# First attention layer of a graph network: a step's messages stay in PSUM, and VectorE clips and weighs them there in one operation

## The chip, the cores and the metric

One core of one Trainium2 chip runs the whole program: a graph network of two attention layers over 6,250 nodes and 206,250 edges. The metric is the device time of one execution in microseconds (us). The kernel before takes 4,619.69 us (median of three runs, 4,619.41 to 4,623.14). The engines go by the names of the profile: PE is TensorE (its sequencer and weight loads are PEq and PEld), DVE is VectorE, ACT is ScalarE, POOL is GpSimd, SP is SyncE, whose queue issues transfers.

## The reference

The first layer is a GATv2 layer with 4 heads of 32 channels, the second a GAT layer with 8 heads of 16. Only the first one's scores concern the change:

```
xl = (x @ Wl + bl).reshape(n, HEADS, C)
xr = (x @ Wr + br).reshape(n, HEADS, C)
ee = (eattr @ We).reshape(-1, HEADS, C)
msg = xl[src_a] + xr[dst_a] + ee
score = jnp.einsum('ehc,hc->eh', jax.nn.leaky_relu(msg, NEG_SLOPE), att)
smax = jax.ops.segment_max(score, dst_a, num_segments=n)
ex = jnp.exp(score - smax[dst_a])
denom = jax.ops.segment_sum(ex, dst_a, num_segments=n)
alpha = ex / (denom[dst_a] + 1e-16)
out = jax.ops.segment_sum(alpha[:, :, None] * xl[src_a], dst_a, num_segments=n)
```

The edges are sorted by destination. The kernel splits the leaky ReLU: slope 0.2 times the message is linear, so its part of the score is made once per node and rides along as a 33rd column of each head; the other part is 0.8 times the positive part of the message, times `att`. A score is then the sum over 33 columns of a head.

## The kernel before, in words

Both layers run through the function `edges`, and each takes about 2.1 ms. A **step** handles one group of 384 edges (three tiles of 128) against one window of 128 destination nodes; five steps make a **batch**; there are 590 steps, 118 batches, for 538 groups. Each engine goes through its own queue in order, and semaphores count finished steps. Call n the number of a step, q = n mod 5 its place in the batch, c the batch before and cc the batch before that.

**GpSimd** gathers the source rows of a group with three indirect DMAs (L907) into a ring of 16 groups; `landed` (L914) counts groups that are in.

**ScalarE** makes the one-hot matrices that send edges to nodes (L991, L998), takes their transposes from PSUM to SBUF (L1009), and clips a step's messages (`relu`, L1014).

**TensorE**, in its step n, does in this order: `messages(n+2)` (L1091 and L1093, the sum of edge term and destination term into one of three PSUM banks, `msg`), `turn_hot(n+3)` (three transposes, L1068), `sums` of step n of batch cc, which is step n-10 (L1133). At q = 1 it does `turn_scores(c)` (L1103) ahead of all this, for which all five steps of c must be scored; behind the sums stand small matmuls for the running maximum (L1108 to L1120).

**VectorE**, in its step n, does in this order: `add_rows(n+1)` (L1204: message from PSUM plus gathered row, written to an SBUF tile `mes`, of which there are three); `add_sums` of step n-10 (L1343, which waits for TensorE's sums of the same step n); at q = 1, 2, 3 a part of the maximum's chain; `weigh(n)` (L1211: times `att`); at some q the scans and more of the chain; `reduce(n)` (L1217: the score, counted by `scored`); and `weigh_rows` (L1331: rows times probabilities) where a batch's probabilities are there.

What holds TensorE back from a message bank is this wait in `messages(g)`, where the bank's former user is step g-3:

```
if b.some_before or q >= RING:
    pe.wait_ge(msg_added, g + 1 - RING)
```

`msg_added` is counted by `add_rows`. With `RING` = 3 and the order above, TensorE's step n needs `add_rows(n-1)`, which VectorE does at the head of its step n-2.

SP loads the edges' features (L956 after a step's messages, L960 after its sums).

Of the kernel before, what the change touches and what calls it, by code (L numbers as in the profile page):

```python
# [23 lines left out]
ALU = mybir.AluOpType  # L24
# [757 lines left out]
def edges(nc, kit, io, t, lay):  # L782
# [11 lines left out]
    with ExitStack() as ctx:  # L794
# [19 lines left out]
        hotT = [sb(f"hotT{i}", [P, GS * P], F32 if edge else BF16) for i in range(RING)]  # L814
        if edge:
            attrT = [sb(f"attrT{i}", [P, GE]) for i in range(NG)]
            mes = [sb(f"mes{i}", [P, GS * H, R]) for i in range(RING)]
        else:

            parts = sb("parts", [P, WINDOWS, 3, H], BF16)  # L820
            rest = sb("rest", [P, 2, WINDOWS, H])
            split = sem("split")
# [28 lines left out]
        if edge:  # L851
            attrs_in = [sem(f"attrs_in{i}") for i in range(NG)]
            vals_in = [sem(f"vals_in{i}") for i in range(RING)]
            relu_made, weighted, padded = sem("relu_made"), sem("weighted"), sem("padded")
        else:
            joined = sem("joined")
        turned, scanned, ends_made = sem("turned"), sem("scanned"), sem("ends_made")
# [109 lines left out]
        @block.scalar  # L967
        def _(act):
            def stage(b):

                if b.reuses:
                    act.wait_ge(hot_made, (b.no - RING + 1) * NG)
                act.activation(place[b.slot][:, :], t.rel_k[:, bass.ds(b.no * G, G)], ACT.Copy, scale=-1.0).then_inc(staged, 1)

            def chain_resets(c):

                if c.some_before:
                    act.wait_ge(chained, 2 * c.no)
                act.activation(chain_r[0:1, 0, :, 1:G + 1], bc(t.rsum_f[0:1, bass.ds(c.no * G, G)].unsqueeze(1), 1, H, G), ACT.Copy)
                act.activation(chain_r[0:1, 1, :, G:0:-1], bc(t.rsum_b[0:1, bass.ds(c.no * G, G)].unsqueeze(1), 1, H, G),  # L980
                               ACT.Copy).then_inc(resets_kept, 1)

            def off_nodes(b, q):

                if q == 0:
                    act.wait_ge(staged, b.no + 1)
                if b.reuses:
                    act.wait_ge(agg_made, (b.no - RING) * NG + q + 1)
                for j in range(GS):
                    s = q * GS + j  # L990
                    ins = act.activation(hot[b.slot][:, s, :], t.iota[:, :], ACT.Abs, bias=place[b.slot][:, s:s + 1])  # L991
                ins.then_inc(off_made, 1)

            def one_hot(b, q):

                act.wait_ge(off_made, b.no * NG + q + 1)
                part = hot[b.slot][:, q * GS:(q + 1) * GS, :]
                act.activation(part, part, ACT.Relu, scale=-1.0, bias=t.ones[:, 0:1]).then_inc(hot_made, 1)  # L998

            def keep_turned(b, q):  # L1000
                g = b.no * NG + q
                act.wait_ge(hot_turned, g + 1)
                if b.some_before or q >= RING:
                    act.wait_ge(msg_made, g + 1 - RING)
                if q == 0:
                    if b.reuses:
                        act.wait_ge(fac_made, b.no - RING + 1)
                    act.activation(hot0[b.slot][:, :], hotT_ps[:, 0:1], ACT.Copy)
                act.activation(hotT[step_slot(b, q)][:, :], hotT_ps[:, 0:GS * P], ACT.Copy).then_inc(hotT_made, 1)  # L1009

            def relu(b, q):
                act.wait_ge(msg_added, b.no * NG + q + 1)
                part = mes[step_slot(b, q)][:, :, 0:C]
                act.activation(part, part, ACT.Relu).then_inc(relu_made, 1)  # L1014

            def probabilities(c):
                act.wait_ge(dif_made, c.no + 1)
                if c.some_before:
                    act.wait_ge(val_made, c.no * NG)
                act.activation(prob[:, 0:HG], dif[:, :, :].rearrange("p g h -> p (g h)"), ACT.Exp).then_inc(prob_made, 1)  # L1020

                act.activation(val[c.slot][:, :, 0:RW].rearrange("p g (h r) -> p g h r", r=R)[:, :, :, C], dif[:, :, :],
                               ACT.Exp).then_inc(prob_kept, 1)

            def factor(c):

                act.wait_ge(inits_taken, c.no + 1)
                if c.some_before:
                    act.wait_ge(rescaled, c.no)
                act.activation(fac[:, :], fac_in[:, :], ACT.Exp, scale=hot0[c.slot][:, 0:1]).then_inc(fac_made, 1)  # L1030

            def batch(b):
                c = behind(b, 1)
                if b.after(2).exists():
                    stage(b.after(2))
                if c:
                    chain_resets(c)
                for q in range(NG):
                    later(b, q, 4, off_nodes)
                    later(b, q, 3, keep_turned)  # L1040
                    later(b, q, 4, one_hot)
                    if edge:
                        later(b, q, 1, relu)
                    if q == 3 and c:
                        probabilities(c)
                        factor(c)

            stage(Batch(0, 0, 0))
            stage(Batch(1, 1, 0))
            act.wait_ge(prepared, PREPARED)  # L1050
            for q in range(4):
                off_nodes(FIRST, q)
                one_hot(FIRST, q)
                if q < 3:
                    keep_turned(FIRST, q)
            if edge:
                relu(FIRST, 0)
            run(act, batch, 1)

        @block.tensor  # L1060
        def _(pe):
# [9 lines left out]
            def messages(b, q):  # L1071

                g = b.no * NG + q
                win = window(g)
                pe.wait_ge(hotT_made, g + 1)
                if edge:
                    pe.wait_ge(attrs_in[q], (b.no + 1) * 16)
                    if b.some_before or q >= RING:
                        pe.wait_ge(msg_added, g + 1 - RING)
                elif q == 0 and b.reuses:  # L1080
                    pe.wait_ge(msg_added, b.no - RING + 1)
                if edge:
                    dst = lay.dst_table[:, bass.ds(win * DW, DW)]
                else:
                    dst = parts[:, :, :, :].rearrange("p w k h -> p (w k h)")[:, bass.ds(win * 3 * H, 3 * H)]
                turned_hot = hotT[step_slot(b, q)]
                for j in range(GS):
                    s = q * GS + j
                    if edge:
                        out = msg[step_slot(b, q)][:, j * RW:(j + 1) * RW]  # L1090
                        pe.matmul(out, attrT[q][:, j * P:(j + 1) * P], t.we[:, :, :].rearrange("k h r -> k (h r)"),  # L1091
                                  start=True, stop=False)
                        ins = pe.matmul(out, turned_hot[:, j * P:(j + 1) * P], dst, start=False, stop=True)  # L1093
                    else:
                        ins = pe.matmul(msg[b.slot][:, s * 3 * H:(s + 1) * 3 * H], turned_hot[:, j * P:(j + 1) * P], dst, start=True, stop=True)
                ins.then_inc(msg_made, 1)
# [68 lines left out]
        def _(dve):  # L1165
            dve.memset(t.acc[:, :], 0.0).then_inc(prepared, 1)
            if edge:
# [2 lines left out]
                dve.wait_ge(padded, NG)  # L1170
                for u in range(NG):
                    dve.memset(attrT[u][DE:DE + 1, :], 1.0).then_inc(prepared, 1)  # L1172
            dve.wait_ge(prepared, PREPARED)
            if not edge:
                table = lay.dst_table[:, :].rearrange("p (w h) -> p w h", h=H)
# [20 lines left out]
            def add_rows(b, q):  # L1196
# [2 lines left out]
                need = needed(g)  # L1199
                dve.wait_ge(msg_made, g + 1)  # L1200
                dve.wait_ge(landed, need)
                if b.some_before or q >= RING:
                    dve.wait_ge(scored, g + 1 - RING)
                dve.tensor_tensor(mes[step_slot(b, q)][:, :, :].rearrange("p a r -> p (a r)"), msg[step_slot(b, q)][:, 0:GS * RW],  # L1204
                                  rows_of(need), ALU.add).then_inc(msg_added, 1)

            def weigh(b, q):

                dve.wait_ge(relu_made, b.no * NG + q + 1)
                part = mes[step_slot(b, q)][:, :, :].rearrange("p (g h) r -> p g (h r)", g=GS)  # L1210
                dve.tensor_tensor(part, part, bc(t.att08[:, :, :].rearrange("p h r -> p (h r)").unsqueeze(1), P, GS, RW), ALU.mult).then_inc(weighted, 1)  # L1211

            def reduce(b, q):
                dve.wait_ge(weighted, b.no * NG + q + 1)
                if b.reuses and q == 0:
                    dve.wait_ge(dif_made, b.no - RING + 1)
                dve.tensor_reduce(score[b.slot][:, :, q * GS:(q + 1) * GS].rearrange("p h g -> p g h"),  # L1217
                                  mes[step_slot(b, q)][:, :, :].rearrange("p (g h) r -> p g h r", h=H), AX, ALU.add).then_inc(scored, 1)

            def scores_gat(b):  # L1220

# [653 lines left out]
```

## Time and profile before

| | |
|---|---|
| median of three runs | 4,619.69 us |
| the profiled execution, its own time | 4,619.09 us |
| its span (first to last instruction) | 4,617.0 us |
| busy share of the span: PE, DVE, ACT, POOL | 73%, 71%, 63%, 69% |
| mean granted TensorE clock | 0.854 |

The span has five parts: preparation (to 105 us), the first layer's edge stage (to about 2,220 us), merging and normalising (to 2,330 us), the second layer's edge stage (to about 4,500 us) and its merge. The shares above mix them; the rows further down are taken from one stage each. A busy matmul engine counts the modelled duration of a matmul and not only its columns.

### The profile page before, as it was taken

How to read it: one execution, taken by the hardware profiler on the slowest of the kernel's cores; microseconds unless marked ns; L12 is line 12 of the kernel's file. 1: busy time of each engine (PE TensorE's matmuls, PEld its weight loads, DVE VectorE, ACT ScalarE, POOL GpSimd, SP SyncE). 2: the span in 40 equal slices, each digit the busy share in tenths (PEclk: the TensorE clock that was granted, in tenths of full speed). 3: DMA queues.
4: the chain of work that ended last, by engine and by line, in shares of the span. 5: the costliest groups of instructions: out<-in, count | busy, mean ns of one | idle time of the engine just before them, and what ended most of it. 6: DMA issues, size and time to landing. Idle time of an engine off the chain costs nothing. (4 is left out here: it accounts for less than half of the span.)

```text
span 4617.0 us, 106679 instructions
## 1 busy us (share of the span) xinstructions
PE 3391.8 (73%) x22438; PEld 2917.8 (63%) x22439; DVE 3285.6 (71%) x9988; ACT 2894.0 (63%) x8364; POOL 3184.8 (69%) x3424
## 2 busy tenths in 40 slices
PE   6899898989889998998535666666666666666672
PEld 4788787878778887887414555555555555555551
DVE  4788888888888888888864555555556555555557
ACT  3877777777777777777115666666666666666660
POOL 1777777777777777777004777777777777777771
PEclk8999999999999999999656777777777777777765
DMA  4444444444444444444122222222222222222223
GB/s 98 113 110 111 108 112 109 109 109 111 108 111 109 112 109 111 109 112 106 30 80 71 60 59 59 59 60 59 59 60 60 59 60 60 59 59 59 59 59 88
DMA packets 447392, 387.12 MB, mean 84 GB/s; under 512 B 308051, under 2 KB 388918, under 8 KB 447194
## 3 DMA queue, kind: packets, MB, share of 16 engines
q0 software_dynamic: 108048, 239.12, 22.9%
q1 hardware_dynamic: 338426, 143.04, 12.3%
q10 hardware_dynamic: 720, 3.21, 0.2%
q14 instruction: 183, 1.50, 0.1%
q8 instruction: 15, 0.25, 0.0%
HBM read 370.93 MB, written 14.15 MB: 83 GB/s over the span
## 5 line engine op out<-in xcount | busy, mean ns | idle before, releaser
L907 POOL DMA_INDIRECT gatv_rows<-table,gatv_idx x1614 | 1578.2, 978 | 483.3 <-issue 449.8
L907 POOL DMA_INDIRECT gat_rows<-table,gat_idx x1614 | 1532.7, 950 | 483.0 <-issue 442.6
L1091 PE MATMUL gatv_msg<-we,gatv_attrT 128*128 128x132 f32 x3540 | 744.4, 292 | 105.3 <-ACT gatv_hotT L1009 68.2
L1133 PE MATMUL gatv_agg<-gatv_val,gatv_hot 128*128 128x201 f32 x3540 | 708.2, 336 | 11.0 <-DVE acc L1343 10.4
L1133 PE MATMUL gat_agg<-gat_val,gat_hot 128*128 128x144 f32 x3540 | 703.3, 349 | 1.8 <-DVE acc L1343 1.8
L1093 PE MATMUL gatv_msg<-xr,gatv_hotT 128*128 x3540 | 691.8, 277 | 0.0
L1091 PEld LDWEIGHTS gatv_msg<-we,gatv_attrT 128*128 128x128 f32 x3540 | 536.8, 190 | 189.5 <-ACT gatv_hotT L1009 84.9
L1133 PEld LDWEIGHTS gat_agg<-gat_val,gat_hot 128*128 128x128 f32 x3540 | 635.5, 248 | 5.1 <-issue 2.4
L1009 ACT ACTIVATE gat_hotT<-gat_hotT_ps 128x384 bf16<-128x384 f32 x590 | 283.5, 481 | 565.8 <-PE gat_hotT_ps L1068 564.1
L991 ACT ACTIVATE gat_hot<-iota,gat_place 128x128 f32<-128x128 f32 x1770 | 577.5, 390 | 69.7 <-PE gat_agg L1133 59.0
L1014 ACT ACTIVATE gatv_mes<-gatv_mes 128x384 f32<-128x384 f32 x590 | 308.2, 522 | 481.8 <-DVE gatv_mes L1204 455.3
L1133 PEld LDWEIGHTS gatv_agg<-gatv_val,gatv_hot 128*128 128x128 f32 x3540 | 584.5, 191 | 19.4 <-issue 17.7
L991 ACT ACTIVATE gatv_hot<-iota,gatv_place 128x128 f32<-128x128 f32 x1770 | 574.6, 387 | 17.3 <-DVE gatv_attrT L1172 14.4
L1093 PEld LDWEIGHTS gatv_msg<-xr,gatv_hotT 128*128 128x128 f32 x3540 | 539.3, 191 | 0.0
L1204 DVE TENSOR_TENSOR gatv_mes<-gatv_msg,gatv_rows 128x396 f32<-128x396 f32 x590 | 334.1, 566 | 273.4 <-issue 201.7
L1068 PE MATMUL gat_hotT_ps<-ident,gat_hot 128*128 128x128 f32 x1770 | 407.0, 352 | 41.3 <-ACT gat_hot L998 23.4
L1233 DVE TENSOR_TENSOR gat_raw<-gat_raw,gat_rows 128x24 f32<-128x24 f32 x590 | 118.5, 201 | 435.9 <-POOLq L914 253.4
L1103 PE MATMUL gat_mx<-ident,gat_score 128*120 128x128 f32 x118 | 48.8, 414 | 497.3 <-DVE gat_score L1238 497.3
L1343 DVE TENSOR_TENSOR acc<-gat_agg,acc 128x144 f32 x590 | 181.6, 308 | 297.4 <-PE gat_agg L1133 281.2
L998 ACT ACTIVATE gat_hot<-gat_hot,ones 128x384 f32<-128x384 f32 x590 | 357.7, 606 | 0.1
L998 ACT ACTIVATE gatv_hot<-gatv_hot,ones 128x384 f32<-128x384 f32 x590 | 356.8, 605 | 0.1
L1103 PEld LDWEIGHTS gat_mx<-ident,gat_score 128*120 128x120 f32 x118 | 19.8, 168 | 522.0 <-issue 522.0
(286 smaller groups left out, 6122.7 us busy)
## 6 DMA issues: line engine op xcount, KB each, us to landing
gatv_attrT<-in_attrT SPq DMA_DIRECT2D x590, 96.0 KB
gatv_val<-in_attr SPq DMA_DIRECT2D x590, 96.0 KB
gatv_rows<-table,gatv_idx POOLq DMA_INDIRECT x1614
gat_rows<-table,gat_idx POOLq DMA_INDIRECT x1614
gat_res<-resets_r SPq DMA_DIRECT2D x118, 60.5 KB
gatv_res<-resets_r SPq DMA_DIRECT2D x118, 30.2 KB
table<-gatp_stage SPq DMA_DIRECT2D x7, 476.0 KB, 3.1
gatm_own<-table POOLq DMA_DIRECT2D x7, 476.0 KB, 4.2
```

The costliest lines, as they stand in the source:

```text
L907: pool.indirect_dma_start(rows[:, at:at + RW], None, lay.table, bass.IndirectOffsetOnAxis(idx[slot // HALF][:, slot % HALF * GS + j:slot % ...
L991: ins = act.activation(hot[b.slot][:, s, :], t.iota[:, :], ACT.Abs, bias=place[b.slot][:, s:s + 1])
L998: act.activation(part, part, ACT.Relu, scale=-1.0, bias=t.ones[:, 0:1]).then_inc(hot_made, 1)
L1009: act.activation(hotT[step_slot(b, q)][:, :], hotT_ps[:, 0:GS * P], ACT.Copy).then_inc(hotT_made, 1)
L1014: act.activation(part, part, ACT.Relu).then_inc(relu_made, 1)
L1068: ins = pe.transpose(hotT_ps[:, j * P:(j + 1) * P], hot[b.slot][:, q * GS + j, :], t.ident[:, :])
L1091: pe.matmul(out, attrT[q][:, j * P:(j + 1) * P], t.we[:, :, :].rearrange("k h r -> k (h r)"), start=True, stop=False)
L1093: ins = pe.matmul(out, turned_hot[:, j * P:(j + 1) * P], dst, start=False, stop=True)
L1133: ins = pe.matmul(agg[q % 2][:, 0:VW], hot[c.slot][:, s, :], val[c.slot][:, s, :], start=j == 0, stop=j == GS - 1)
L1204: dve.tensor_tensor(mes[step_slot(b, q)][:, :, :].rearrange("p a r -> p (a r)"), msg[step_slot(b, q)][:, 0:GS * RW], rows_of(need), ALU.ad ...
L1233: dve.tensor_tensor(part, part, rows_of(need).rearrange("p (g h r) -> p g h r", h=H, r=R)[:, :, :, C], ALU.add).then_inc(joined, 1)
L1343: dve.tensor_tensor(a, agg[q % 2][:, 0:VW], a, ALU.add).then_inc(added, 1)
```

## The change

The tiles `mes` go. `add_rows` writes its sum back into the PSUM bank that it reads. ScalarE's `relu` goes. `weigh` takes the maximum with zero and multiplies by 0.8 `att` in one `scalar_tensor_tensor`, in place in PSUM, over the 32 channels of each head alone (the 33rd column stays as it is); its second operand is `wide_att`, an SBUF tile of 128 x 384 into which `att` is spread once ahead of the stage. `reduce` reads PSUM. A message bank is now in use until `reduce` is done, so TensorE's wait for it is on `scored`, with the same count as before.

```diff
-            mes = [sb(f"mes{i}", [P, GS * H, R]) for i in range(RING)]
+            wide_att = sb("wide_att", [P, GS * H, C])
...
-            def relu(b, q):
-                act.wait_ge(msg_added, b.no * NG + q + 1)
-                part = mes[step_slot(b, q)][:, :, 0:C]
-                act.activation(part, part, ACT.Relu).then_inc(relu_made, 1)
...
                     if b.some_before or q >= RING:
-                        pe.wait_ge(msg_added, g + 1 - RING)
+                        pe.wait_ge(scored, g + 1 - RING)
...
+                dve.tensor_copy(wide_att[:, :, :].rearrange("p (g h) c -> p g h c", h=H),
+                                bc(t.att08[:, :, 0:C].unsqueeze(1), P, GS, H, C)).then_inc(spread_att, 1)
+                dve.wait_ge(spread_att, 1)
...
-                if b.some_before or q >= RING:
-                    dve.wait_ge(scored, g + 1 - RING)
-                dve.tensor_tensor(mes[step_slot(b, q)][:, :, :].rearrange("p a r -> p (a r)"), msg[step_slot(b, q)][:, 0:GS * RW],
-                                  rows_of(need), ALU.add).then_inc(msg_added, 1)
+                part = msg[step_slot(b, q)][:, 0:GS * RW]
+                dve.tensor_tensor(part, part, rows_of(need), ALU.add).then_inc(msg_added, 1)
...
-                dve.wait_ge(relu_made, b.no * NG + q + 1)
-                part = mes[step_slot(b, q)][:, :, :].rearrange("p (g h) r -> p g (h r)", g=GS)
-                dve.tensor_tensor(part, part, bc(t.att08[:, :, :].rearrange("p h r -> p (h r)").unsqueeze(1), P, GS, RW), ALU.mult).then_inc(weighted, 1)
+                dve.wait_ge(msg_added, b.no * NG + q + 1)
+                part = messages_of(b, q)[:, :, 0:C]
+                dve.scalar_tensor_tensor(part, part, 0.0, wide_att[:, :, :], ALU.max, ALU.mult).then_inc(weighted, 1)
...
                 dve.tensor_reduce(score[b.slot][:, :, q * GS:(q + 1) * GS].rearrange("p h g -> p g h"),
-                                  mes[step_slot(b, q)][:, :, :].rearrange("p (g h) r -> p g h r", h=H), AX, ALU.add).then_inc(scored, 1)
+                                  messages_of(b, q).rearrange("p (g h) r -> p g h r", h=H), AX, ALU.add).then_inc(scored, 1)
```

## Rows read from the trace of the kernel before

**Rows 1.** Busy us by stretch: PE, PEld, DVE, ACT, POOL, clock, DMA share, GB/s.
```profile
230.00:2190.00 1960.00, 1770.96 (x12711) 1579.86 (x12710) 1672.39 (x4861) 1421.45 (x4086) 1501.35 (x1580) 1.00 0.46 110
2330.00:4500.00 2170.00, 1348.00 (x8330) 1121.74 (x8330) 1265.12 (x4314) 1312.23 (x3862) 1551.99 (x1689) 0.75 0.27 62
```

**Rows 2.** Groups by line, 200 to 2,150 us: count | busy us, mean ns | idle before.
```profile
L907 POOL DMA_INDIRECT gatv_rows<-table,gatv_idx x1514 | 1480.4, 978 | 452.9 <-issue 421.5 <-DMA gatv_rows<-table,gatv_idx 26.2 <-DVE gatv_val L1331 5.2
L1204 DVE TENSOR_TENSOR gatv_mes<-gatv_msg,gatv_rows 128x396 f32<-128x396 f32 x551 | 312.1, 566 | 254.7 <-issue 198.8 <-POOLq L914 45.9 <-DVE gatv_score L1217 2.9
L1211 DVE TENSOR_TENSOR gatv_mes<-gatv_mes,att 128x396 f32<-128x396 f32 x550 | 304.7, 554 | 0.0
L1217 DVE TENSOR_REDUCE gatv_score<-gatv_mes 128x12 f32<-128x396 f32 x551 | 303.6, 551 | 3.8
```

**Rows 3.** The tile of gathered rows: ns min/median/max, first and last start.
```profile
L907 POOL DMA_INDIRECT gatv_rows<-table,gatv_idx x1614: 938/944/1590, 105.6 to 2184.3; - x180
L1204 DVE TENSOR_TENSOR gatv_mes<-gatv_msg,gatv_rows x590: 550/570/573, 127.5 to 2201.3; 128x396 f32<-128x396 f32 x197
```

**Rows 4.** Timeline of PE and DVE around a batch's turn: start, duration.
```profile
1215.33 0.37 DVE L1343 TENSOR_TENSOR acc<-gatv_agg,acc 128x201 f32 x1
1216.78 0.56 DVE L1217 TENSOR_REDUCE gatv_score<-gatv_mes 128x12 f32<-128x396 f32 x1
1217.48 0.27 PE L1103 MATMUL gatv_mx<-ident,gatv_score 128*60 128x128 f32 x1 [0.38 <-DVE gatv_score L1217]
1218.11 0.46 PE L1091 MATMUL gatv_msg<-we,gatv_attrT 128*128 128x132 f32 x2 [0.35 <-ACT gatv_hotT L1009]
1219.59 0.53 DVE L1217 TENSOR_REDUCE gatv_score<-gatv_mes 128x12 f32<-128x396 f32 x1
```

**Rows 5.** Timeline of PE: one step without a wait inside it.
```profile
1202.47 0.46 PE L1091 MATMUL gatv_msg<-we,gatv_attrT 128*128 128x132 f32 x2 [0.33 <-issue]
1203.90 0.49 PE L1068 MATMUL gatv_hotT_ps<-ident,gatv_hot 128*128 128x128 f32 x3
1204.23 1.19 PE L1133 MATMUL gatv_agg<-gatv_val,gatv_hot 128*128 128x201 f32 x6
1205.82 0.38 PE L1115 MATMUL gatv_mx<-gatv_gap,ones 1*128 1x4 f32 x2
```

**Rows 6.** Timeline of DVE: from adding sums to scoring, q = 0 to 3.
```profile
1200.14 0.37 DVE L1343 TENSOR_TENSOR acc<-gatv_agg,acc 128x201 f32 x1
1201.66 0.54 DVE L1217 TENSOR_REDUCE gatv_score<-gatv_mes 128x12 f32<-128x396 f32 x1
...
1203.28 0.37 DVE L1343 TENSOR_TENSOR acc<-gatv_agg,acc 128x201 f32 x1
1205.38 0.55 DVE L1217 TENSOR_REDUCE gatv_score<-gatv_mes 128x12 f32<-128x396 f32 x1
...
1207.00 0.37 DVE L1343 TENSOR_TENSOR acc<-gatv_agg,acc 128x201 f32 x1
1208.90 0.55 DVE L1217 TENSOR_REDUCE gatv_score<-gatv_mes 128x12 f32<-128x396 f32 x1
...
1210.82 0.37 DVE L1343 TENSOR_TENSOR acc<-gatv_agg,acc 128x201 f32 x1
1212.00 0.57 DVE L1217 TENSOR_REDUCE gatv_score<-gatv_mes 128x12 f32<-128x396 f32 x1
```

**Rows 7.** Preparation, DVE groups by form: operations of the kinds that come in.
```profile
L366 DVE SCALAR_TENSOR_TENSOR keyx<-inside,node 128x384 f32<-128x384 f32 x5 | 2.8, 559 | 0.2
L363 DVE TENSOR_SCALAR rel<-dstr,shift 128x384 f32<-128x384 int32 x5 | 2.1, 413 | 0.0
```

**Rows 8.** Timeline of PE and one stretch: a pause and what followed.
```profile
264.70 0.26 PE L1113 MATMUL gatv_mx<-ones,gatv_before 1*60 1x1 f32 x2 [1.42 <-DVE gatv_gap L1284]
265.38 0.80 PE L1091 MATMUL gatv_msg<-we,gatv_attrT 128*128 128x132 f32 x2
268.17 0.76 PE L1068 MATMUL gatv_hotT_ps<-ident,gatv_hot 128*128 128x128 f32 x3
```
```profile
260.00:280.00 20.00, 18.40 (x126) 16.76 (x125) 16.61 (x51) 13.75 (x39) 15.27 (x18) 0.91 0.46 109
```

More of the change, by code:

```diff
@@ L853, in edges @@
             vals_in = [sem(f"vals_in{i}") for i in range(RING)]
-            relu_made, weighted, padded = sem("relu_made"), sem("weighted"), sem("padded")
+            spread_att, weighted, padded = sem("spread_att"), sem("weighted"), sem("padded")
         else:
@@ L1041, in batch @@
                     later(b, q, 4, one_hot)
-                    if edge:
-                        later(b, q, 1, relu)
                     if q == 3 and c:
@@ L1055, in _ @@
                     keep_turned(FIRST, q)
-            if edge:
-                relu(FIRST, 0)
             run(act, batch, 1)
@@ L1201, in add_rows, with messages_of @@
                 dve.wait_ge(landed, need)
-                if b.some_before or q >= RING:
-                    dve.wait_ge(scored, g + 1 - RING)
-                dve.tensor_tensor(mes[step_slot(b, q)][:, :, :].rearrange("p a r -> p (a r)"), msg[step_slot(b, q)][:, 0:GS * RW],
-                                  rows_of(need), ALU.add).then_inc(msg_added, 1)
+                part = msg[step_slot(b, q)][:, 0:GS * RW]
+                dve.tensor_tensor(part, part, rows_of(need), ALU.add).then_inc(msg_added, 1)
+            def messages_of(b, q):
+                return msg[step_slot(b, q)][:, 0:GS * RW].rearrange("p (a r) -> p a r", r=R)
             def weigh(b, q):
-                dve.wait_ge(relu_made, b.no * NG + q + 1)
-                part = mes[step_slot(b, q)][:, :, :].rearrange("p (g h) r -> p g (h r)", g=GS)
-                dve.tensor_tensor(part, part, bc(t.att08[:, :, :].rearrange("p h r -> p (h r)").unsqueeze(1), P, GS, RW), ALU.mult).then_inc(weighted, 1)
+                dve.wait_ge(msg_added, b.no * NG + q + 1)
+                part = messages_of(b, q)[:, :, 0:C]
+                dve.scalar_tensor_tensor(part, part, 0.0, wide_att[:, :, :], ALU.max, ALU.mult).then_inc(weighted, 1)
             def reduce(b, q):
```

## The prediction

> **What bounds the kernel now.** I read the stretches by stage first [rows 1]. In the first layer's edge stage TensorE shows 1,771 of 1,960 us busy, VectorE 1,672, ScalarE 1,421 and GpSimd 1,501, which looks like a kernel bound by TensorE. The groups by line correct that [rows 2]: GpSimd's 1,514 gathers have 452.9 us of idle time in front of them, and 421.5 of it is "issue", some 0.3 us in front of each, while it waited only 5.2 us for VectorE to free a slot. With 0.978 + 0.300 us a gather, three a group, 538 groups need 538 x 3 x 1.278 = 2,063 us. VectorE's first operation of a step starts at 127.5 and the 590th at 2,201.3 [rows 3], which is 2,074 us, or 2,073.8 / 589 = 3.52 us a step and 17.60 us a batch of five. So GpSimd sets the pace from end to end, and the 254.7 us of idle time in front of L1204 is VectorE waiting for the next group. TensorE and VectorE have room, but little.
>
> The second thing to read is how TensorE and VectorE stand to each other, in the timeline around a batch's turn [rows 4]. VectorE's reduce at 1216.78 is the last of batch c (q = 4), and TensorE's transpose of c's scores (L1103) starts at 1217.48, 0.14 us after that reduce has ended. By the order of the queues that transpose stands at the head of TensorE's step n = 5b + 1, while the reduce is VectorE's step n - 2. TensorE thus runs a step ahead of VectorE: it begins the messages of its step n at 1218.11, and VectorE's reduce of step n - 1 ends only at 1219.59 + 0.53 = 1220.12. That lead is what keeps `add_sums` from waiting for TensorE: the sums that it adds at 1215.33 were made a step before.
>
> **The change, part by part.**
>
> *The wait on a message bank.* TensorE's `messages(n+2)` now waits for `reduce(n-1)` instead of `add_rows(n-1)`, at the head of its step n. In the rows that would have moved the start from 1218.11 to 1220.12 + 0.14. Behind this wait on TensorE's queue stand the step's transposes and its sums; and VectorE's `add_sums` of the same step n waits for these sums, ahead of `weigh(n)` and `reduce(n)`. So there is a closed ring: reduce(n-1), messages, transposes, sums, add_sums, weigh(n), reduce(n). The lead of a step is gone; the two engines take turns, and only `weigh_rows` and `add_rows` of VectorE lie beside TensorE's part. The ring's length, at full clock:
> - TensorE, from its first message matmul to the end of the sums: 1202.47 to 1204.23 + 1.19, 2.95 us [rows 5]. Five a batch: 14.75.
> - From one engine to the other and back: 0.14 each way (the row of L1103; I take the same for the way to VectorE). Five times 0.28: 1.40.
> - VectorE, from the start of `add_sums` to the end of `reduce`, in which it waits for nothing now: 2.06, 2.65, 2.45 and 1.75 us for q = 0 to 3 [rows 6], and 1215.33 to 1216.78 + 0.56, 2.01, for q = 4 [rows 4]. Sum 10.92.
> - At q = 2 the rescan needs three small matmuls behind the sums; the last ends 0.78 us behind them in a step where part of that was a wait [rows 5]. I add 0.3.
>
> Sum 27.37 us a batch against 17.60.
>
> *The operations in PSUM.* `weigh` loses 12 of 396 elements, becomes a scalar_tensor_tensor and reads and writes PSUM; `reduce` reads PSUM. A scalar_tensor_tensor of 384 elements took 559 ns in SBUF [rows 7], where the multiplication takes 554; L1204, which reads PSUM, takes 566 [rows 2]. I take +0.02 us a step, 0.1 a batch, so the ring is 27.5, or 5.5 a step. No row writes PSUM from VectorE; for that I allow from -0.02 to +0.2 us a step for both together, -12 to +118 us over 590 steps. Beside this stands the Trainium skill, "VectorE: DVE Perf Modes", in its section on the TRN2 errata: a PSUM source has 120 cycles of fixed cost instead of 58. At the 0.96 GHz that the page gives, an estimate from it is 65 ns for each of two operations, 77 us over 590 steps. The rows have 12 ns for the step from SBUF to a PSUM source, and I go by them.
>
> *ScalarE's clipping.* It goes from an engine with 539 us of idle time in the stretch [rows 1], and L1211, which waited for it, has 0.0 us of idle time in front [rows 2]. It was hidden behind `add_sums` and the chain's operations, so nothing is gained.
>
> *Spreading `att`.* One operation of 384 elements, once: between 413 and 559 ns [rows 7]. Hidden or not, it is below what can be told apart.
>
> *`add_rows`* writes PSUM and no longer waits for `scored`; it lies beside TensorE's part, with over a microsecond to spare. GpSimd, SP and ScalarE are all ahead of a ring of 27.5 us.
>
> *TensorE's clock.* The pause on TensorE is now in every step: 5.5 - 2.95 = 2.5 us, broken at q = 1 to 3 by small matmuls. The trace before shows what a pause can do [rows 8]: after one of 1.42 us, the messages of a step took 265.38 to 268.17, 2.79 us instead of 1202.47 to 1203.90, 1.43. The stretch around it was granted 0.91; (1 - 0.91) x 2 x 20 = 3.6 us of it at 1.2 GHz, the rest at 2.4. In the second layer, where TensorE is 62% busy in pieces, the mean is 0.75 [rows 1]; here it would be about (2.95 + 0.2) / 5.5 = 57%. One slow piece in each step gives +1.36 us; a clock of 0.75 spread evenly gives 2.95 / 0.75 - 2.95 = +0.98. I take +1.2 a step, 6.0 a batch. The ends are 0 (no fall) and, all at 1.2 GHz, 2.79 / 1.43 = 1.95 times 2.95, +2.8 a step.
>
> **The sum.** 27.5 + 6.0 = 33.5 us a batch, 15.9 more than now. The first two batches have no sums; 116 remain: +1,844. The profiled execution took 4,619.1 (span 4,617.0), which is 0.6 below the median; I forecast 6,460 us. The second layer and the rest keep their time.
>
> **Rivals.**
> - *The ring at full clock.* For it: over almost all of the stage the clock is 1.00 with shorter pauses [rows 1]. Against it: 1.42 us was enough once. 116 x (27.5 - 17.6) = 1,148: about 5,770 us.
> - *The clock stays low.* Each step then takes 5.5 + 2.8 = 8.3 us: 116 x (41.5 - 17.6) = 2,772, about 7,390. Against it: at the low clock TensorE's part is 5.75 of 8.3 us, so it is busier than the second layer's, which gets half of its time at 2.4 GHz.
> - *GpSimd stays the pace, and its gathers get faster* (the other side). VectorE's `weigh` had both inputs in SBUF and now has one in PSUM. Gathers take 944 ns in the median and 978 in the mean [rows 2, 3]; if the difference is VectorE in their way and all of it goes, 34 ns x 1,614 = 55 us: 4,565. It decides only while the ring takes less than 17.6 us a batch, 3.52 a step. TensorE's 2.95 and the two ways' 0.28 leave 0.29 for VectorE's part, whose shortest is 1.75. The Trainium skill, "GPSIMD Engine Reference", key points, has GpSimd share its SBUF interfaces with VectorE and lose where an instruction there has two inputs in SBUF; the spread of the gathers agrees, but it matters only under that bound.
> - *The turns overlap more than I read*, if part of TensorE's step (weight loads above all) goes ahead of the wait: between 4,630 and 5,700.
>
> **Chances.** The ring with a clock that falls for part of each step (5,900 to 6,900): 70%. At full clock or near it (5,700 to 5,900): 14%. Low nearly throughout (above 6,900): 7%. More overlap, but slower: 5%. GpSimd's pace: 4%, half of it faster, half the same. The range 5,700 to 6,900 holds the first two, 84%; it takes in PSUM's bounds. 0.2%, some 9 us, is what a measurement can tell from none: faster 0.02, same 0.02, slower 0.96.
>
> **What would show it.** In the profile after, PE L1091 should wait for DVE `gatv_score` L1217 in nearly all of 590 steps, and DVE `acc` L1343 for PE `gatv_agg`, over 1.5 us each; GpSimd should wait for VectorE's `gatv_val`; the first layer's stage should take about 3.9 ms, at a clock near 0.75, the second layer what it takes now. `weigh` and `reduce` near 0.57 us. It is wrong if L1343 waits for little, if the clock stays at 1.00 (then 5,770), or if the gathers still run without a wait.

## The result, and the profile after

The changed kernel takes 6,531.62 us (median of four runs, 6,530.21 to 6,547.81) against 4,619.86 before: a ratio of 1.4144, 95% interval 1.4119 to 1.4168. It is slower by 1,912 us; 6,460 was forecast, in a range from 5,700 to 6,900.

The first layer's edge stage carries all of it. The stretches after (us; busy us of PE, PEld, DVE, ACT, POOL; clock; DMA share; GB/s), the first inside the first layer's stage, the second inside the second layer's:

```profile
300.00:4100.00 3800.00, 2575.22 (x12750) 2360.06 (x12751) 1673.07 (x4884) 1216.51 (x3547) 1435.63 (x1569) 0.77 0.24 57
4260.00:6430.00 2170.00, 1348.53 (x8324) 1122.07 (x8324) 1265.04 (x4314) 1312.53 (x3862) 1553.51 (x1690) 0.75 0.27 62
```

Against [rows 1] the second layer has not moved (TensorE 1,348.53 us busy in 2,170, before 1,348.00). In the first, VectorE and GpSimd do the work of before in nearly twice the time: 1,673 us of VectorE in 3,800 us, before 1,672 in 1,960. No engine is near full, which is what taking turns looks like. TensorE's granted clock, 1.00 before, is 0.77: with 1.2 and 2.4 GHz as its two levels, (1 - 0.77) x 2 = 46% of the stretch at 1.2 GHz.

The waits of the same 3,800 us (engine, its line, whom it waited for: us in total, times, longest):

```profile
DVE acc L1338 <- PE gatv_agg L1124: 2092.6, 555, 5.3
POOL gatv_rows L907 <- DVE gatv_val L1326: 1698.7, 312, 19.4
PE gatv_msg L1082 <- DVE gatv_score L1212: 1225.2, 555, 2.8
```

Both links of the ring are there, in 555 steps each: TensorE's messages wait for the score, 2.2 us a step, and VectorE's `add_sums` (L1343 before, L1338 now) waits for TensorE's sums, 3.8 us a step. Before, VectorE's idle time stood in front of L1204, which needs the gathered rows [rows 2]; now GpSimd waits for VectorE.

The tiles' rows (ns min/median/max, first and last start in us) carry the pace and the prices:

```profile
L1197 DVE TENSOR_TENSOR gatv_msg<-gatv_msg,gatv_rows x590: 558/570/579, 128.2 to 4127.9; 128x396 f32<-128x396 f32 x197
L1206 DVE SCALAR_TENSOR_TENSOR gatv_msg<-gatv_msg,gatv_wide_att x590: 528/555/567, 130.9 to 4130.9; 128x384 f32<-128x384 f32 x197
L1212 DVE TENSOR_REDUCE gatv_score<-gatv_msg x590: 535/556/573, 131.5 to 4132.0; 128x12 f32<-128x396 f32 x197
...
L907 POOL DMA_INDIRECT gatv_rows<-table,gatv_idx x1614: 938/944/1080, 106.4 to 4044.0; - x180
```

(4,127.9 - 128.2) / 589 = 6.79 us a step, against 3.52 [rows 3]. The first ten steps, which have no sums to wait for, are short: the eleventh addition starts at 161.6 in the timeline, so from there on a step takes (4,127.9 - 161.6) / 579 = 6.85 us. One step of it, from the timelines of DVE and PE (start, duration):

```profile
2011.21 0.57 DVE L1212 TENSOR_REDUCE gatv_score<-gatv_msg 128x12 f32<-128x396 f32 x1
...
2016.60 0.37 DVE L1338 TENSOR_TENSOR acc<-gatv_agg,acc 128x201 f32 x1 [3.88 <-PE gatv_agg L1124]
...
2018.02 0.56 DVE L1212 TENSOR_REDUCE gatv_score<-gatv_msg 128x12 f32<-128x396 f32 x1
```
```profile
2011.83 0.49 PE L1082 MATMUL gatv_msg<-we,gatv_attrT 128*128 128x132 f32 x2 [1.73 <-DVE gatv_score L1212]
...
2013.60 0.85 PE L1059 MATMUL gatv_hotT_ps<-ident,gatv_hot 128*128 128x128 f32 x3
2014.23 2.22 PE L1124 MATMUL gatv_agg<-gatv_val,gatv_hot 128*128 128x201 f32 x6
...
2018.73 0.47 PE L1082 MATMUL gatv_msg<-we,gatv_attrT 128*128 128x132 f32 x2 [2.27 <-DVE gatv_score L1212]
```

The score is done at 2011.78, TensorE starts 0.05 us later, its sums end at 2016.45 (4.62 us instead of the 2.95 of [rows 5]: messages 1.77 instead of 1.43, transposes 0.63 instead of 0.33, sums 2.22 instead of 1.19), VectorE adds them 0.15 us later and has scored at 2018.58: 6.80 us, and every microsecond of them is one engine or the other.

### The profile page after: what moved, and what is told of

Same layout as the page of the kernel before. It is cut to its first block and busy times, and to the rows that moved or that the text cites. A ratio compares the mean times of both kernels' runs of the same rounds, so it can differ in the third digit from the quotient of the medians.

```text
span 6546.0 us, 106053 instructions
## 1 busy us (share of the span) xinstructions
PE 4234.6 (65%) x22438; PEld 3732.3 (57%) x22439; DVE 3279.5 (50%) x9989; ACT 2669.5 (41%) x7774; POOL 3127.2 (48%) x3424
## 5 line engine op out<-in xcount | busy, mean ns | idle before, releaser
L1082 PE MATMUL gatv_msg<-we,gatv_attrT 128*128 128x132 f32 x3540 | 1017.0, 382 | 1285.8 <-DVE gatv_score L1212 1282.3
L1082 PEld LDWEIGHTS gatv_msg<-we,gatv_attrT 128*128 128x128 f32 x3540 | 764.4, 266 | 1411.1 <-issue 727.3
L1338 DVE TENSOR_TENSOR acc<-gatv_agg,acc 128x201 f32 x590 | 217.0, 368 | 2183.1 <-PE gatv_agg L1124 2182.7
L1009 ACT ACTIVATE gatv_hotT<-gatv_hotT_ps 128x384 f32<-128x384 f32 x590 | 288.6, 489 | 1821.6 <-PE gatv_hotT_ps L1059 1821.6
L1084 PE MATMUL gatv_msg<-xr,gatv_hotT 128*128 x3540 | 989.5, 376 | 0.0
L1124 PE MATMUL gatv_agg<-gatv_val,gatv_hot 128*128 128x201 f32 x3540 | 933.7, 413 | 1.8 <-DVE acc L1338 1.8
L1124 PEld LDWEIGHTS gatv_agg<-gatv_val,gatv_hot 128*128 128x128 f32 x3540 | 826.4, 259 | 3.3 <-issue 2.3
L1084 PEld LDWEIGHTS gatv_msg<-xr,gatv_hotT 128*128 128x128 f32 x3540 | 815.6, 281 | 0.0
L1059 PE MATMUL gatv_hotT_ps<-ident,gatv_hot 128*128 128x128 f32 x1770 | 446.1, 383 | 21.0 <-ACT gatv_hot L998 21.0
L1059 PEld LDWEIGHTS gatv_hotT_ps<-ident,gatv_hot 128*128 128x128 f32 x1770 | 355.7, 212 | 21.6 <-issue 19.0
L1197 DVE TENSOR_TENSOR gatv_msg<-gatv_msg,gatv_rows 128x396 f32<-128x396 f32 x590 | 335.5, 569 | 19.8 <-PE gatv_msg L1084 12.4
```

The lines of the kernel that those rows point to most:

```text
L1059: ins = pe.transpose(hotT_ps[:, j * P:(j + 1) * P], hot[b.slot][:, q * GS + j, :], t.ident[:, :])
L1124: ins = pe.matmul(agg[q % 2][:, 0:VW], hot[c.slot][:, s, :], val[c.slot][:, s, :], start=j == 0, stop=j == GS - 1)
L1197: dve.tensor_tensor(part, part, rows_of(need), ALU.add).then_inc(msg_added, 1)
L1338: dve.tensor_tensor(a, agg[q % 2][:, 0:VW], a, ALU.add).then_inc(added, 1)
```

## The experiments

The theory: the wait on `scored`, ahead of TensorE's messages, transposes and sums, closes a ring with `add_sums`, and the pauses that it makes cost TensorE's clock. The rivals: the operations in PSUM, a bank held too long in any order, a ring that is longer by itself.

**e1, the wait alone.** The kernel before, with the wait of the change and nothing else; clipping on ScalarE, everything behind the addition in SBUF.

```diff
-                        pe.wait_ge(msg_added, g + 1 - RING)
+                        pe.wait_ge(scored, g + 1 - RING)
```

> The kernel before with one line changed: TensorE's wait for a message bank is on the scores instead of on the added rows; the clipping stays on ScalarE and everything behind the addition stays in SBUF. Theory (the ring of turns: the wait for reduce(n-1) ahead of a step's messages, transposes and sums, and add_sums behind these sums): the ring is the same, since VectorE's operations in it take 554, 551 ns there against 555, 556 ns in the changed kernel, so 6,450 to 6,600 us, with L1343 waiting for TensorE's sums about 3.8 us in nearly every step and a clock of 0.75 to 0.78. Rival (the operations in PSUM, or their traffic on the banks, cost the time): this kernel has none of them and stays near 4,620.

Measured: 6,565.86 us, ratio 1.4212 (1.4189 to 1.4236). Its stretch, and its longest wait between 300 and 3,300 us:

```profile
300.00:4100.00 3800.00, 2579.29 (x12662) 2361.77 (x12661) 1660.50 (x4845) 1421.40 (x4076) 1444.91 (x1567) 0.77 0.24 56
...
DVE acc L1343 <- PE gatv_agg L1133: 1657.3, 434, 5.2
```

The same clock, the same 3.8 us a step in front of `add_sums` (1,657.3 / 434). One line, without any operation in PSUM, makes the whole loss. The changed kernel, which has the rest of the change on top of that line, takes 0.5% less time.

**e2, the pause filled.** The changed kernel with seven multiplications at the end of each of TensorE's steps, whose result nobody uses (`FILL` is 7).

```diff
+                    if edge and cc and (b.exists() if q + 2 < NG else b.after().exists()):
+                        for _ in range(FILL):
+                            pe.matmul(agg[(q + 1) % 2][:, 256:256 + P], t.ident[:, :], t.iota[:, :], start=True, stop=True)
```

> The changed kernel with seven extra 128x128 multiplications of constants (their result is not used) on TensorE at the end of each step, into the bank of sums that nobody uses at that time: some 1.5 us of work at 2.4 GHz, inside TensorE's pause of 2.0 to 2.9 us. Theory (about 1.2 to 1.3 us of each step's 6.79 is TensorE at 1.2 GHz, because it pauses): with the pause filled the clock stays near 1.00 and the step falls to the ring at full clock, 5.5 us, 5,770 us in all (5,700 to 5,900). Rival (the clock is not what stretches the step; the ring itself is longer than I added up): 6,500 us or, as the extra work delays the messages where it does not fit, more.

Measured: 5,800.31 us, ratio 1.2561 (1.254 to 1.2582). The stretch, the tile's row of L1201, and two of VectorE's waits between 300 and 3,300 us:

```profile
300.00:3300.00 3000.00, 2615.86 (x19940) 2414.44 (x19939) 1642.23 (x4745) 1172.26 (x3447) 1420.77 (x1546) 1.00 0.29 70
...
L1201 DVE TENSOR_TENSOR gatv_msg<-gatv_msg,gatv_rows x590: 557/571/579, 127.0 to 3381.2; 128x396 f32<-128x396 f32 x197
...
DVE acc L1342 <- PE gatv_agg L1125: 1248.4, 539, 2.7
...
DVE gatv_fwd L1244 <- PE gatv_mx L1095: 78.0, 108, 0.7
```

More work for TensorE made the kernel 731 us faster than the changed one. The clock is 1.00 and the step (3,381.2 - 127.0) / 589 = 5.52 us, or 5.56 from the eleventh addition on (160.5 us), where the prediction's ring at full clock had 5.5. The ring stays closed, with 2.3 us of waiting a step. The fill has a price of its own: at q = 0 the scans now wait for the transposed scores, which stand behind it (last line), 0.72 us a batch; in the changed kernel they did not wait. So of the 1,912 us lost, at least 731 are the clock and at most 1,180 the ring. With the fill's price, 116 x 0.72 = 84 us, an estimate is 815 for the clock and a ring of 5.4 us.

**e4, sums and chain ahead of the messages.** The changed kernel, with another order on TensorE in the first layer; the second layer keeps its order. The edit, as the first layer runs it:

```diff
-                    later(b, q, 2, messages)
-                    later(b, q, 3, turn_hot)
                     if cc:
                         sums(cc, q)
                     if c and q in (1, 2, 3):
                         (turn_ends, turn_inits, turn_tops)[q - 1](c)
+                    later(b, q, 2, messages)
+                    later(b, q, 3, turn_hot)
```

> The changed kernel, first layer only: TensorE does the sums of a step and the small matmuls of the maximum's chain ahead of the messages, so that only messages and transposes stand behind the wait for the scores. Everything in PSUM as in the changed kernel. Theory: the ring is cut, for add_sums(n) no longer needs anything that waits for reduce(n-1); what is left needs about 2.7 us a step, and GpSimd's gathers set the pace again: 4,620 us, L1343 waiting for little, clock 1.00. With the message operations reading PSUM, gathers may take 945 ns instead of 978, as they do in the changed kernel, and then it goes to 4,565. Rival (the operations in PSUM are slower in themselves, or a bank held until the score is too long in any order): above 5,500.

Measured: 4,569.97 us, ratio 0.9895 (0.9879 to 0.9912): faster than the changed kernel, and 1.05% faster than the kernel before. Its stretch, and in 200 to 2,100 us the groups of `add_sums` and of the gathers (count | busy us, mean ns | idle before):

```profile
230.00:2140.00 1910.00, 1757.39 (x12739) 1581.69 (x12737) 1667.92 (x4875) 1171.66 (x3547) 1451.12 (x1579) 1.00 0.47 113
...
L1346 DVE TENSOR_TENSOR acc<-gatv_agg,acc 128x201 f32 x551 | 197.9, 359 | 3.8 <-issue 2.8 <-PE gatv_agg L1124 0.9
L907 POOL DMA_INDIRECT gatv_rows<-table,gatv_idx x1512 | 1434.2, 949 | 452.9 <-issue 418.5 <-DVE gatv_val L1334 24.4 <-DMA gatv_rows<-table,gatv_idx 10.1
```

`add_sums` waits 3.8 us in all instead of 2,092.6, with the messages still in PSUM and the wait still on `scored`. GpSimd sets the pace again, and its gathers take 949 ns instead of the 978 of [rows 2]: 29 x 1,614 = 47 us, where 48 are measured.

**e3, the sums alone ahead.** As e4, but the chain's small matmuls stay behind the messages. The edit, again as the first layer runs it:

```diff
+                    if cc:
+                        sums(cc, q)
                     later(b, q, 2, messages)
                     later(b, q, 3, turn_hot)
-                    if cc:
-                        sums(cc, q)
```

> The changed kernel with the sums alone ahead of the messages; the small matmuls of the maximum's chain (q = 1 to 3) stay behind messages and transposes, so behind the wait for the scores. Theory: the link through add_sums is cut in all five steps, but at q = 1, 2, 3 VectorE's part of the chain still waits for a matmul behind the messages. After reduce(n-1) such a matmul's result comes about 2.2, 2.7 and 2.2 us later, VectorE would be there after 1.4, 1.35 and 0.9 us: some 0.8 + 1.35 + 1.3 = 3.5 us a batch on top of VectorE's 14.8 without waits, 18.3 us, where GpSimd needs 17.2: 4,700 us (4,580 to 4,800). Rival (the ring through the sums is only part; the chain's ring is as long): three of five steps stay at 5 us or more, over 5,200.

Measured: 4,830.77 us, ratio 1.0428 (1.041 to 1.0445), above the range that I gave. VectorE's timeline of one batch and the start of the next, the operations that waited:

```profile
1200.19 0.21 DVE L1273 COPY gatv_chain_m<-gatv_mx 1x60 f32<-1x60 f32 x1 [1.00 <-PE gatv_mx L1100]
1205.19 0.15 DVE L1293 COPY gatv_init<-gatv_mx 60x2 f32<-60x2 f32 x1 [1.43 <-PE gatv_mx L1106]
1209.58 0.26 DVE L1310 TENSOR_TENSOR gatv_dif<-gatv_score,gatv_mx 128x60 f32<-128x60 f32 x1 [1.26 <-PE gatv_mx L1111]
1216.08 0.41 DVE L1248 TENSOR_TENSOR_SCAN gatv_fwd<-gatv_res,gatv_mx 60x128 f32<-60x128 f32 x1 [0.52 <-PE gatv_mx L1094]
...
1219.56 0.21 DVE L1273 COPY gatv_chain_m<-gatv_mx 1x60 f32<-1x60 f32 x1 [1.01 <-PE gatv_mx L1100]
```

The three waits that I priced (0.8, 1.35, 1.3) are there as 1.00, 1.43 and 1.26. The fourth, 0.52 us for the transpose of the scores at q = 0, I had left out. The batch takes 1219.56 - 1200.19 = 19.37 us, of which the four waits are 4.21; the rest, 15.2, I had put at 14.8. The sums alone ahead take back some 1,700 of the 1,912 us: the link through the sums was most of the ring, and the chain keeps a smaller one.

**e5, the single operation in SBUF.** The other half of the change alone: the changed kernel, with the tiles `mes` and the wait on `msg_added` back.

```diff
+            mes = [sb(f"mes{i}", [P, GS * H, R]) for i in range(RING)]
...
-                        pe.wait_ge(scored, g + 1 - RING)
+                        pe.wait_ge(msg_added, g + 1 - RING)
...
-                part = msg[step_slot(b, q)][:, 0:GS * RW]
-                dve.tensor_tensor(part, part, rows_of(need), ALU.add).then_inc(msg_added, 1)
+                if b.some_before or q >= RING:
+                    dve.wait_ge(scored, g + 1 - RING)
+                dve.tensor_tensor(mes[step_slot(b, q)][:, :, :].rearrange("p a r -> p (a r)"), msg[step_slot(b, q)][:, 0:GS * RW],
+                                  rows_of(need), ALU.add).then_inc(msg_added, 1)
...
-                return msg[step_slot(b, q)][:, 0:GS * RW].rearrange("p (a r) -> p a r", r=R)
+                return mes[step_slot(b, q)][:, :, :]
```

> The other half of the change alone: ScalarE's clipping goes and VectorE clips and weighs in one operation, but on the SBUF tile of before, so a bank is free once the rows are added. Theory: the clipping was hidden and GpSimd sets the pace, so the time is that of before within 0.5%, 4,600 to 4,640 us; gathers as before near 978 ns, since both inputs of the operation are in SBUF. Rival (the single operation slows VectorE or the gathers): over 4,660; rival (the clipping was on the path): under 4,580.

Measured: 4,615.47 us, ratio 0.9993 (0.9984 to 1.0003). ScalarE lost 236 us of busy time in the stretch of [rows 1] (1,421.45 to 1,185.19), and nothing came of it: the clipping had been hidden.

```profile
230.00:2190.00 1960.00, 1773.06 (x12740) 1584.43 (x12739) 1669.45 (x4873) 1185.19 (x3538) 1496.02 (x1580) 0.99 0.46 110
```

**e7, e5 with the order of e4.** The two edits together. It differs from e4 in where a message lies once the rows are added, SBUF instead of PSUM, and with that in what a bank waits for (`msg_added` instead of `scored`).

> e5 (clipping and weighing in one operation, in SBUF, bank free once the rows are added) with the order of TensorE of e4 (sums and chain first). It differs from e4 by one thing: where the operation reads and writes. Theory (e4 is faster than before because the operation has one input in PSUM instead of two in SBUF, and GpSimd's gathers, which set the pace, are held up less): gathers near 974 ns on average and 4,610 to 4,620 us, as e5. Rival (e4's gain is the order of TensorE): 4,565 to 4,575 us, as e4.

Measured: 4,624.83 us against 4,633.22 for the kernel before in the same session, ratio 0.9984 (0.9974 to 0.9993). That is above the 4,610 to 4,620 expected, but so is the kernel before, which took 4,618 beside e4 and e5. As ratios, e5 and e7 agree within 0.1%, and e4's 0.9895 stands apart. The gathers, of e5 and then of e7, in 200 to 2,100 us:

```profile
L908 POOL DMA_INDIRECT gatv_rows<-table,gatv_idx x1478 | 1440.0, 974 | 442.5 <-issue 404.0 <-DMA gatv_rows<-table,gatv_idx 30.2 <-DVE gatv_val L1329 8.2
```
```profile
L908 POOL DMA_INDIRECT gatv_rows<-table,gatv_idx x1469 | 1442.9, 982 | 440.2 <-issue 402.4 <-DMA gatv_rows<-table,gatv_idx 33.2 <-DVE gatv_val L1337 4.6
```

So neither the single operation nor the order makes e4's gain. It needs the message in PSUM, and shows in the gathers: 949 ns there, 974 and 982 with the message in SBUF, where the operation has both inputs there.

## Why the prediction held, point by point, and where it did not

- *GpSimd sets the pace, and TensorE runs a step ahead of VectorE.* Held. The lead read from [rows 4] was the whole case: e1 takes it away and nothing else, and loses 42%; e4 gives it back for the sums.
- *The ring at full clock, 5.5 us a step.* Held, by e2: 5.56 with the fill, some 5.4 without it.
- *TensorE's clock, +1.2 us a step at 0.75.* The mechanism held (0.77; e2 takes it away), the term was too small. The mean of 145 steps in the timelines from 1,000 to 2,000 us, first message matmul to end of the sums, is 4.39 us, so +1.44 instead of +1.2. I had taken a value between +0.98 and +1.36, one slow piece a step [rows 8], and the measured one lies above both: in the step above all three pieces are slower. The other terms in these steps: 0.10 and 0.15 us on the two ways (I had 0.14 each), 2.20 for VectorE (2.26 with q = 2 and PSUM). Together they make 6.83 there, against the 6.70 of the forecast; over the stage from the eleventh addition on it is 6.85: (6.85 - 6.70) x 580 = 87 us, and the profiled execution, 6,547.81 us, lies 88 above the forecast. Of the closeness of the number some is luck: the clock's term alone was short by 0.24 x 580 = 139 us, and the other two, too large by 0.03 and 0.06, gave 52 of it back.
- *The rescan at q = 2, 0.3 us a batch.* Too large: in the stretch of 3,800 us VectorE stood idle in front of the operation that needs these matmuls (L1285) for 19.6 us in all, 0.18 a batch at most.
- *PSUM operations.* The mean of L1206 is 545 ns in 300 to 4,100 us, against 543 for the same operation in SBUF in e5; that of `reduce` is 556, against 551 in SBUF [rows 2]; writing PSUM from VectorE, which no row showed, costs `add_rows` 570 ns in the median, as before [rows 3]. The 65 ns an operation that I estimated from "VectorE: DVE Perf Modes" in the Trainium skill do not show; the measurement decides. The changed kernel's group, and e5's in 200 to 2,100 us:

```profile
L1206 DVE SCALAR_TENSOR_TENSOR gatv_msg<-gatv_msg,gatv_wide_att 128x384 f32<-128x384 f32 x555 | 302.6, 545 | 0.1
```
```profile
L1209 DVE SCALAR_TENSOR_TENSOR gatv_mes<-gatv_mes,gatv_wide_att 128x384 f32<-128x384 f32 x537 | 291.4, 543 | 0.1
```

- *ScalarE's clipping is worth nothing.* Held, by e5.
- *GpSimd's pace with faster gathers.* As a forecast for this kernel it was out, for the reason given: the ring takes twice GpSimd's time. As a mechanism it was real. The changed kernel's gathers take 944 ns in the mean (1,422.2 us for 1,506 of them in 300 to 4,100 us), against 978 [rows 2], and at most 1,080, where before the longest was 1,590 [rows 3], and e4, which gets the ring under GpSimd's pace, takes the time that I had given it, 4,565 against 4,569.97. The Trainium skill, "GPSIMD Engine Reference", key points, names contention with VectorE instructions that have two inputs in SBUF; e4 against e7 agrees with it.
- *What would show it.* The waits came as told, and GpSimd waits for VectorE; `add_sums` waits 3.8 us a step rather than "over 1.5", and `weigh` and `reduce` take a little less than the 0.57 us given (0.545 and 0.556).
- *The rival at full clock* leaned on shorter pauses in the stage before. That was misread: the stage holds a pause of 2.20 us at full clock (last section).

## What to carry to other kernels

A buffer that is given back later in a step need cost nothing by the length of the delay (e4); the cost lies in what stands behind the wait on the same queue: look for work there that the engine which gives the buffer back itself needs next, for then two engines that ran side by side take turns. What cured it here was the order of the queue, with whatever the other engine needs ahead of the wait; more banks were not tried. And a closed ring can be dearer on TensorE than its sum at full clock, for the pauses that it makes can bring the clock down: here that was at least 731 of 1,912 us.

## What the runs showed of the hardware

I had not expected to see how sharply gathers suffer from VectorE. In the timelines of the kernel before, from 400 to 1,400 us, 774 gathers took 27.5 us in all beyond 0.944 each. The 314 of them that ran beside L1211 (both inputs in SBUF) for some of their time hold 27.1 of this, the other 460 hold 0.3. In e5, whose single operation also has both inputs in SBUF, 313 gathers ran beside it and hold 20.7 of 21.3 us. In e4, where the same operation has one input in PSUM, 339 ran beside it and hold 2.2 us. The addition of rows has one input in PSUM in all three; the 284 gathers of the kernel before that ran beside it, and not beside L1211, hold nothing.

And the length of a pause does not by itself tell whether the clock falls. In e3 TensorE's messages waited for the score in 432 steps, 0.73 us on average and at most 1.4, and the stretch was granted 1.00:

```profile
230.00:2330.00 2100.00, 1783.72 (x12427) 1551.14 (x12428) 1617.07 (x4755) 1142.07 (x3456) 1419.69 (x1548) 1.00 0.40 100
...
PE gatv_msg L1082 <- DVE gatv_score L1220: 315.3, 432, 1.4
```

In the kernel before, a single pause of 1.42 us was followed by slow matmuls [rows 8], and one of 2.20 us was not; the messages behind it took 1474.89 to 1476.34, 1.45 us:

```profile
1474.18 0.26 PE L1113 MATMUL gatv_mx<-ones,gatv_before 1*60 1x1 f32 x2 [2.20 <-DVE gatv_gap L1284]
...
1474.89 0.49 PE L1091 MATMUL gatv_msg<-we,gatv_attrT 128*128 128x132 f32 x2
...
1476.34 0.49 PE L1068 MATMUL gatv_hotT_ps<-ident,gatv_hot 128*128 128x128 f32 x3
```

The changed kernel has a pause in every step, 1.73 and 2.27 us around the step above, and there the granted clock was 0.77. Which pauses bring it down these runs do not tell.
